# A vision tower in one kernel: the embedding stage unrolled with four tiles in flight, its normalised tokens kept by grid column, ten tiles normalised on GpSimd

## The chip, the cores and the metric

The kernel runs on one core of a Trainium2 chip. It is written instruction by instruction for each engine: TensorE (PE in the profile; PEld is its weight load), VectorE (DVE), ScalarE (ACT), GpSimd (POOL) and SyncE (SP, which starts most of the transfers). The engines run side by side, each in its own program order, and meet at semaphores. The time is the device time of one launch in microseconds (us), the median of several runs.

## The reference

```python
def reference(x, tok_W, latent_w, latent_b, Wd_w, Wd_b, out_w, out_b, w_gate, w_up, w_down):
    h = patches_of_16(x) @ tok_W                    # 64 images, 6 x 6 patches of 768 values, 256 channels
    n = layernorm(h)
    kv = n @ latent_w + latent_b                    # 72 values a token
    q = einsum('btc,hcl->bhtl', n, Wd_w) + Wd_b     # 16 heads
    p = softmax(causal(q @ kv.T / 4))
    h = h + concat_heads(p @ kv) @ out_w + out_b
    n = layernorm(h)
    g, u = bitlinear(n, w_gate), bitlinear(n, w_up) # activations in 8 bits, weights -1, 0, 1
    return h + bitlinear(square(relu(g)) * u, w_down)
```

There are 64 x 36 = 2304 tokens, 18 tiles of 128. Everything is float32; the kernel gets that accuracy by splitting a number into a high and a low part and multiplying three times (high by high, low by high, high by low).

## The kernel before

It has three stages, one after the other. The change is to the first; two lines of the second follow from it.

**First stage, embedding and first layer norm.** A tile is one grid column `w` (0 to 5) of one block `k` (0 to 2) of 128 rows of patches, t = 6k + w. For a tile, GpSimd copies the patch values in order (`xo`, L240), PE turns them (`x_transposes`, six 128x128 transposes, L395), ACT keeps the high part (`xT_hi`, L254) and DVE the low part (`xT_lo`, L300), PE multiplies with the embedding weights (18 matmuls, L408), and ACT copies the result into `h` (L262). DVE takes mean and variance (`stats` L311, `mv` L314), ACT the root (`std` L264), DVE the reciprocal (L316) and the normalised tile `xn` (L320). PE turns `xn` (two transposes, L419), ACT keeps the high part (`xnT_hi`, L267) and DVE the low part (`xnT_lo`, L324). `xo`, `xT`, `stats`, `mv`, `std`, `xn` and their PSUM banks exist twice.

The order on each engine is written out in `tower` and `step`: in the step of tile t an engine works first for tile t+1 (`has_next`), then for t (`has_tile`), then for t-1 (`has_last`). Tiles 2 to 5 and 8 to 11 run in a loop of two tiles a turn. `xnT` holds the tokens in image order, so a tile, one grid column, is written six elements apart (`column`). During the last seven tiles DVE also finds the ranges of the attention weights (`ranges`, L334 and others), whose result goes through PE twice (`most_turned`, L432, and `pow_spread`, L436), and ACT and DVE split the query weights (`wq_hi` L281, `wq_lo` L381). SP starts the loads; block 2 of x is asked for behind all small weights, in both versions.

**Second stage, attention**, in eight groups of 288 tokens (8 images), pipelined over three groups. The chunks of q (c = 0 to 8) and the keys (c = 9, `LC`) are six matmuls each (`q_chunk`, L621), read from `xnT`. ACT adds the bias and keeps the high part (`q_high`, L791; keys L795), DVE the low part (`q_low`, L898; keys L901). From the third group on, the key product is followed on PE by the output products of an older group (`output`, L711) with the scores (L646) between them; in the first three groups the scores follow the keys at once, and they wait for q to travel through a DMA and a copy on DVE (L912).

**Third stage, feed-forward**, is not touched.

## Time and profile before

| | |
|---|---|
| time before, median of 3 runs (lowest, highest) | 504.31 us (503.02, 504.45) |
| the profiled execution | 502.95 us, its span 501.0 us, TensorE clock granted 0.865 |
| first stage, up to the first product of attention | 0 to 103.0 us |
| attention stage | 103 to about 355 us |
| feed-forward stage | about 355 to 501 us |
| busy over the span | PE 72%, DVE 72%, ACT 55%, POOL 33% |

The span is from the first to the last instruction; the launch around it makes 1.95 us in the profiled execution. Busy shares are means over three stages with different limits, so they don't say what bounds the first. For that one reads the stage by itself: who waits for whom in it, and one tile in order of time. A matmul's row is longer than its share of PE, since matmuls overlap; distances between starts are what counts there.

### The profile page before, as it was taken

How to read it: one execution, taken by the hardware profiler on the slowest of the kernel's cores; microseconds unless marked ns; L12 is line 12 of the kernel's file. 1: busy time of each engine (PE TensorE's matmuls, PEld its weight loads, DVE VectorE, ACT ScalarE, POOL GpSimd, SP SyncE). 2: the span in 40 equal slices, each digit the busy share in tenths (PEclk: the TensorE clock that was granted, in tenths of full speed). 3: DMA queues.
4: the chain of work that ended last, by engine and by line, in shares of the span. 5: the costliest groups of instructions: out<-in, count | busy, mean ns of one | idle time of the engine just before them, and what ended most of it. 6: DMA issues, size and time to landing. Idle time of an engine off the chain costs nothing. (4 is left out here: it accounts for less than half of the span.)

```text
span 501.0 us, 9464 instructions
## 1 busy us (share of the span) xinstructions
PE 360.2 (72%) x3281; PEld 265.9 (53%) x3281; DVE 362.9 (72%) x798; ACT 276.0 (55%) x459; POOL 167.6 (33%) x153
## 2 busy tenths in 40 slices
PE   0987869376495989797979795877466665686564
PEld 0887768355384767585757483645323333343333
DVE  1378887755676877778695947566488989999972
ACT  2365455541846645647364636871446766766664
POOL 1755341020411423415070616201033434344441
PEclk9999898777878789899999887978875979978886
DMA  8951000021314232323333247330000000000000
GB/s 327 264 177 65 1 1 1 0 61 49 105 28 147 88 114 90 98 97 88 111 81 130 71 141 253 106 97 11 2 0 0 22 22 10 21 21 21 21 21 33
DMA packets 33403, 37.51 MB, mean 75 GB/s; under 512 B 7776, under 2 KB 32608, under 8 KB 32864
## 3 DMA queue, kind: packets, MB, share of 16 engines
q1 hardware_dynamic: 33088, 37.05, 23.2%
q8 instruction: 17, 0.28, 0.2%
q10 hardware_dynamic: 288, 0.10, 0.1%
q14 instruction: 10, 0.08, 0.1%
HBM read 13.55 MB, written 2.36 MB: 32 GB/s over the span
## 5 line engine op out<-in xcount | busy, mean ns | idle before, releaser
L1235 POOL TENSOR_TENSOR square<-relu 128x1024 f32<-128x1024 f32 x18 | 34.1, 1892 | 81.5 <-ACT relu L1267 81.5
L1056 POOL TENSOR_TENSOR e<-s,top 128x64 f32<-128x64 f32 (+4 forms) x40 | 21.8, 577 | 114.6 <-DVE top L941 114.6
L791 ACT ACTIVATE qp<-ps,qbias 128x288 f16<-128x288 f32 x72 | 35.9, 502 | 27.9 <-PE ps L621 27.4
L621 PE MATMUL ps<-xnT_hi,wq_hi 128*128 128x288 f16 (+1 forms) x144 | 44.6, 310 | 4.3 <-PEq L108 2.4
L711 PE MATMUL ps<-z_hi,ow_hi 128*128 128x288 f16 x144 | 43.5, 302 | 4.3 <-DVE z_lo L990 3.5
L240 POOL TENSOR_SCALAR xo<-xr 128x768 f32<-128x768 f32 x17 | 36.3, 2138 | 29.3 <-PE ps L395 29.3
L646 PE MATMUL ps<-kst,qt_memory 72*128 72x8 f16 (+3 forms) x768 | 33.0, 174 | 17.3 <-DVE qt_memory L912 17.2
L621 PE MATMUL ps<-xnT_lo,wq_hi 128*128 128x288 f16 (+1 forms) x144 | 44.5, 309 | 0.0
L898 DVE SCALAR_TENSOR_TENSOR qp<-ps,qbias,qp 128x288 f16<-128x288 f32 x72 | 35.6, 502 | 12.2 <-ACT qp L791 11.8
L621 PE MATMUL ps<-xnT_hi,wq_lo 128*128 128x288 f16 (+1 forms) x144 | 44.4, 308 | 0.0
L813 ACT COPY y<-ps 72x512 f32<-72x512 f32 x64 | 36.4, 577 | 12.8 <-PE ps L685 12.4
L711 PE MATMUL ps<-z_lo,ow_hi 128*128 128x288 f16 x144 | 43.4, 301 | 0.0
L711 PE MATMUL ps<-z_hi,ow_lo 128*128 128x288 f16 x144 | 43.3, 301 | 0.0
L683 PE MATMUL ps<-aT,v 108*72 108x512 f16 x64 | 26.1, 413 | 23.0 <-DVE aT L957 16.6
L408 PE MATMUL ps<-tokw_hi,xT_hi 128*128 128x256 f32 x108 | 35.1, 325 | 10.1 <-DVE xT_lo L300 10.1
L646 PEld LDWEIGHTS ps<-kst,qt_memory 72*128 72x128 f16 x768 | 29.6, 99 | 21.4 <-issue 16.8
L987 DVE CAST z_hi<-z 128x864 f16<-128x864 f32 x24 | 33.4, 1407 | 2.5 <-DMA z<-y 2.5
L883 ACT ACTIVATE outT<-ps,obias,out_scale 128x288 f32<-128x288 f32 (+1 forms) x16 | 9.4, 587 | 45.5 <-PE ps L711 45.5
L1060 POOL TENSOR_TENSOR z_lo<-z,z_hi 128x1728 f16<-128x1728 f32 (+1 forms) x8 | 26.3, 3289 | 23.4 <-DVE z_hi L987 23.4
L912 DVE COPY qt_memory<-qT_memory 72x1024 f16<-72x1024 f16 x64 | 22.2, 417 | 16.3 <-DMA qT_memory<-qp 16.3
L408 PE MATMUL ps<-tokw_lo,xT_hi 128*128 128x256 f32 x108 | 33.1, 307 | 0.0
L408 PE MATMUL ps<-tokw_hi,xT_lo 128*128 128x256 f32 x108 | 33.1, 306 | 0.0
(169 smaller groups left out, 1046.5 us busy)
## 6 DMA issues: line engine op xcount, KB each, us to landing
qT_memory<-qp SPq DMA_DIRECT2D x72, 144.0 KB
z<-y SPq DMA_DIRECT2D x72, 144.0 KB
xr<-in_x_dram SPq DMA_DIRECT2D x2, 2304.0 KB, 11.7
xr<-in_x_dram SPq DMA_DIRECT2D x2, 1152.0 KB, 8.8
out_dram<-h SPq DMA_DIRECT2D x18, 128.0 KB, 1.7
wd<-in_L_attn_Wd_w_dram SPq DMA_DIRECT2D x2, 576.0 KB
z<-in_L_attn_out_w_dram SPq DMA_DIRECT2D x9, 128.0 KB
qT_memory<-in_L_ffn_w_gate_dram SPq DMA_DIRECT2D x1, 1024.0 KB, 5.4
```

The lines of the kernel that those rows point to most:

```text
L240: pool.tensor_scalar(xo[:, t % 2, :].rearrange("p (a r) -> p a r", r=RUN), xr[:, k % 2, :, w, :], 1.0, None, ALU.mult).then_inc(x_ordered, 1)
L408: mm = pe.matmul(ps[:, 4 + u, 0:C], a[:, u, c, :], wt[:, c, :], start=(c == 0 and n == 0), stop=(c == FC - 1 and n == 2))
L621: mm = pe.matmul(ps[0:m, Q_BANKS[c % 3], 0:GT], w, xt[:, kc, bass.ds(g * GT, GT)], start=(n == 0), stop=(n == 3 * KC - 1))
L646: mm = pe.matmul(dst, rows, keys, start=(part == 0), stop=(part == 2))
L683: pe.matmul(ps[0:L, Y_BANKS[b], :].rearrange("p (h j t) -> p j h t", j=NJ, t=T8), v[:, i, :], aT[:, n, b * NJ * P:(b + 1) * NJ * P], start ...
L711: mm = pe.matmul(ps[:, m, 0:GT], w[:, c, m * P:(m + 1) * P], zz[:, c, :], start=(n == 0), stop=(n == 3 * LC - 1))
L791: nc.scalar.activation(qp[:, c, 0, :], ps[:, Q_BANKS[c % 3], 0:GT], ACT.Identity, bias=qbias[:, c:c + 1]).then_inc(q_hi, 1)
L813: nc.scalar.copy(y[:, :, i * TOK:i * TOK + NJ * T8], ps[0:L, Y_BANKS[i % 2], :].rearrange("p (h t) -> p h t", h=H)).then_inc(y_kept, 1)
L898: dve.scalar_tensor_tensor(out=qp[:, c, 1, :], in0=ps[:, Q_BANKS[c % 3], 0:GT], scalar=qbias[:, c:c + 1], in1=qp[:, c, 0, :], op0=ALU.add, ...
L987: dve.tensor_copy(z_hi[:, part, :], z[:, part, :]).then_inc(z_hi_done, 1)
L1060: pool.tensor_tensor(z_lo[:, z_dve(g):LC, :], z[:, z_dve(g):LC, :], z_hi[:, z_dve(g):LC, :], ALU.subtract).then_inc(z_lo_pool, 1)
L1235: pool.tensor_tensor(square[:, 1 - j, :], relu[:, :], relu[:, :], ALU.mult).then_inc(square_done, 1)
```

## The change

The first stage is written out in full, 21 steps (`STEPS`) for 18 tiles. In step s PE multiplies tile s, turns x of tile s+2 and turns `xn` of tile s-2; ACT and DVE take tile s+1's `xT`, tile s-1's statistics and tile s-3's `xnT`; GpSimd orders tile s+3. From tile 8 on (`DVE_NORMS`) GpSimd makes `xn`. The range instructions lie in steps 8 to 14 (the largest one split in two), the query weights are split in four halves in steps 15 to 18. `xnT` is kept with the grid column as an outer index, so a tile is one unbroken run of 128 tokens for each half of the channels. For that, `q_chunk` reads six runs of 48 tokens for a q chunk, whose PSUM result is then in column order and is read back in token order by `q_high` and `q_low` (`by_row`, steps of 48 elements); for the keys the matmul itself reads in token order, each element 384 elements from the one before. The embedding weights are loaded on ACT's queue instead of SP's.

```diff
-        xnT_hi = sb("xnT_hi", [P, KC, TOKENS], F16)
+        xnT_hi = sb("xnT_hi", [P, KC, GRID, BLOCKS * P], F16)
...
+            STEPS = range(TILES + 3)
+            DVE_NORMS = 8
+            W_PARTS = 2 * KC
...
+            def kept(xnT, t):
+                k, w = divmod(t, GRID)
+                return xnT[:, :, w, k * P:(k + 1) * P]
...
             def _(pool):
...
+                for t in range(3):
+                    reorder(t)
+                for s in STEPS:
+                    if tile_in(s + 3):
+                        reorder(s + 3)
+                    t = s - 1
+                    if tile_in(t) and t >= DVE_NORMS:
+                        u = t % 2
+                        pool.wait_ge(rstd_done, t + 1)
+                        pool.wait_ge(xn_transposed, t - 1)
+                        pool.tensor_scalar(xn[:, u, :], tile_of(t), mv[:, u, 0:1], rstd[:, u:u + 1], ALU.subtract, ALU.mult).then_inc(normed, 1)
...
             def _(act):
                 act.dma_start(ident[:, :], consts[:, 0:P]).then_inc(consts_in, 16)
+                act.dma_start(tokw[:, :, :], tok_w.rearrange("(c p) n -> p c n", p=P)).then_inc(tokw_in, 16)
...
+                x_high(0)
+                for s in STEPS:
+                    t = s - 1
+                    if tile_in(t):
                         act.wait_ge(embedded, t + 1)
+                        nc.scalar.copy(tile_of(t), ps[:, 4 + t % 2, 0:C]).then_inc(h_kept, 1)
+                    if tile_in(s + 1):
+                        x_high(s + 1)
+                    if tile_in(t):
                         act.wait_ge(mv_done, t + 1)
...
+                    t = s - 3
+                    if tile_in(t):
+                        act.wait_ge(xn_transposed, t + 1)
+                        nc.scalar.copy(kept(xnT_hi, t), ps[:, 6 + t % 2, 0:C].rearrange("p (k t) -> p k t", k=KC)).then_inc(xn_hi, 1)
+                    n = s - 15
+                    if 0 <= n < W_PARTS:
+                        act.wait_ge(prep, 16)
...
             def _(dve):
...
+                x_low(0)
+                for s in STEPS:
+                    t = s - 1
+                    if tile_in(t):
+                        u = t % 2
+                        dve.wait_ge(h_kept, t + 1)
+                        dve.bn_stats(stats[:, u, :], tile_of(t)).then_inc(stats_done, 1)
...
+                        dve.bn_aggr(mv[:, u, :], stats[:, u, :]).then_inc(mv_done, 1)
+                    if tile_in(s + 1):
+                        x_low(s + 1)
+                    if tile_in(t):
+                        dve.wait_ge(std_done, t + 1)
+                        dve.reciprocal(rstd[:, u:u + 1], std[:, u:u + 1]).then_inc(rstd_done, 1)
+                    if tile_in(t) and t < DVE_NORMS:
...
+                    ranges(s)
+                    t = s - 3
+                    if tile_in(t):
+                        dve.wait_ge(xn_hi, t + 1)
+                        dve.tensor_tensor(kept(xnT_lo, t), ps[:, 6 + t % 2, 0:C].rearrange("p (k t) -> p k t", k=KC),
+                                          kept(xnT_hi, t), ALU.subtract).then_inc(xn_split, 1)
+                    if 0 <= s - 15 <= W_PARTS:
+                        weights_low(s - 15)
...
             def _(pe):
...
+                    if tile_in(s + 2):
+                        x_transposes(s + 2)
+                    t = s - 2
+                    if tile_in(t):
+                        pe.wait_ge(normed, t + 1)
...
+                    if s == 11:
+                        pe.wait_ge(prep, 10)
+                        pe.wait_ge(xn_split, 9)
+                        pe.transpose(ps[0:3, 6, C:C + P], most[:, 0:3], ident[:, :]).then_inc(most_turned, 1)
...
+            def by_row(q):
+
+                return q.rearrange("p (w r) -> p r w", w=GRID)
...
-                            mm = pe.matmul(ps[0:m, Q_BANKS[c % 3], 0:GT], w, xt[:, kc, bass.ds(g * GT, GT)],
+                            tokens = xt[:, kc, :, bass.ds(g * (GT // GRID), GT // GRID)]
+                            if c == LC:
+                                tokens = tokens.rearrange("p w r -> p r w")
+                            mm = pe.matmul(ps[0:m, Q_BANKS[c % 3], 0:GT], w, tokens,
...
-                        nc.scalar.activation(qp[:, c, 0, :], ps[:, Q_BANKS[c % 3], 0:GT], ACT.Identity, bias=qbias[:, c:c + 1]).then_inc(q_hi, 1)
+                        nc.scalar.activation(qp[:, c, 0, :].rearrange("p (r w) -> p r w", w=GRID), by_row(ps[:, Q_BANKS[c % 3], 0:GT]), ACT.Identity, bias=qbias[:, c:c + 1]).then_inc(q_hi, 1)
```

On DVE, one tile of the loop in the first stage read before (the low part of x for the next tile, then everything of this tile, then the last tile's `xnT_lo`):

```order
L300 TENSOR_TENSOR xT_lo<-ps,xT_hi 128x768
L311 ISA
L311 BN_STATS stats<-h 128x6
L314 BN_AGGR mv<-stats 128x2
L316 RECIPROCAL rstd<-std 128x1
L320 TENSOR_SCALAR xn<-h,mv,rstd 128x256
L324 ISA
L324 TENSOR_TENSOR xnT_lo<-ps,xnT_hi 128x2x128
```

and reads now, in step 9 (`most` is a range instruction, line numbers are those of the changed kernel):

```order
L365 BN_STATS stats<-h 128x6
L369 BN_AGGR mv<-stats 128x2
L298 TENSOR_TENSOR xT_lo<-ps,xT_hi 128x768
L374 RECIPROCAL rstd<-std 128x1
L302 TENSOR_REDUCE most<-wd 128x1
L384 TENSOR_TENSOR xnT_lo<-ps,xnT_hi 128x2x128
```

The low part of x now lies between the variance and the reciprocal that waits for ACT's root, and `xn` has left DVE.

On GpSimd the first stage was 19 instructions of one kind after the four constants; the changed kernel has, from the third row of `xo` on:

```order
L224 TENSOR_SCALAR xo<-xr 128x768 x12
L237 TENSOR_SCALAR xn<-h,mv,rstd 128x256
L224 TENSOR_SCALAR xo<-xr 128x768
L237 TENSOR_SCALAR xn<-h,mv,rstd 128x256
L224 TENSOR_SCALAR xo<-xr 128x768
L237 TENSOR_SCALAR xn<-h,mv,rstd 128x256
L224 TENSOR_SCALAR xo<-xr 128x768
L237 TENSOR_SCALAR xn<-h,mv,rstd 128x256
L224 TENSOR_SCALAR xo<-xr 128x768
L237 TENSOR_SCALAR xn<-h,mv,rstd 128x256
L224 TENSOR_SCALAR xo<-xr 128x768
L237 TENSOR_SCALAR xn<-h,mv,rstd 128x256 x5
```

Five orderings alternate with normalisations, and five normalisations stand alone at the end.

## Rows read from the trace of the kernel before

**Rows 1.** First stage: us, busy us of PE, PEld, DVE, ACT, POOL; clock, DMA.
```profile
13.00:102.50 89.50, 68.24 (x471) 63.20 (x471) 66.38 (x130) 45.98 (x76) 36.19 (x17) 0.91 0.23 68
```

**Rows 2.** Waits of the first stage, 13 to 103 us: total us, times, longest.
```profile
ACT std L264 <- DVE mv L314: 30.1, 17, 4.0
...
PE ps L432 <- DVE most L343: 2.8, 1, 2.8
```

**Rows 3.** One tile of the first stage on DVE: start us, us, instruction.
```profile
60.95 1.08 DVE L300 TENSOR_TENSOR xT_lo<-ps,xT_hi 128x768 fp32r<-128x768 f32 x1
61.95 0.41 DVE L311 BATCH_NORM_STATS2 stats<-h 128x6 f32 x1
62.46 0.18 DVE L314 BATCH_NORM_AGGREGATE mv<-stats 128x2 f32<-128x6 f32 x1
63.01 0.16 DVE L316 RECIPROCAL rstd<-std 128x1 f32<-128x1 f32 x1 [0.36 <-ACT std L264]
63.30 0.41 DVE L320 TENSOR_SCALAR xn<-h,mv,rstd 128x256 f32 x1
64.05 1.03 DVE L324 TENSOR_TENSOR xnT_lo<-ps,xnT_hi 128x256 f32 x1 [0.34 <-ACT xnT_hi L267]
64.79 1.07 DVE L300 TENSOR_TENSOR xT_lo<-ps,xT_hi 128x768 fp32r<-128x768 f32 x1
```

**Rows 4.** Order of time on PE, the second tile's products to the third's.
```profile
21.52 0.36 PE L408 MATMUL ps<-tokw_hi,xT_hi 128*128 128x256 f32 x1
...
23.98 0.82 PE L395 MATMUL ps<-ident,xo 128*128 128x128 f32 x6
24.58 0.38 PE L408 MATMUL ps<-tokw_hi,xT_hi 128*128 128x256 f32 x1
```

**Rows 5.** Groups by shape, 0 to 115 us: busy us, mean ns, idle before.
```profile
L240 POOL TENSOR_SCALAR xo<-xr 128x768 f32<-128x768 f32 x17 | 36.3, 2138 | 29.3 <-PE ps L395 29.3
...
L281 ACT ACTIVATE wq_hi<-wd,shrink 128x1152 f16<-128x1152 f32 x2 | 4.8, 2399 | 0.0
...
L381 DVE SCALAR_TENSOR_TENSOR wq_lo<-wd,shrink,wq_hi 128x1152 f16<-128x1152 f32 x2 | 4.6, 2278 | 2.0 <-ACT wq_hi L281 2.0
...
L334 DVE TENSOR_REDUCE most<-wd 128x1 f32<-128x1152 f32 x2 | 2.6, 1299 | 0.0
```

**Rows 6.** Clock in one stretch of the first stage, same columns as rows 1.
```profile
54.00:59.00 5.00, 4.87 (x28) 4.87 (x29) 3.60 (x9) 2.40 (x5) 0.32 (x1) 0.66 0.01 2
```

**Rows 7.** Order of time on DVE and PE, where the first stage ends.
```profile
101.68 1.01 DVE L324 TENSOR_TENSOR xnT_lo<-ps,xnT_hi 128x256 f16<-128x256 f32 x1 [0.28 <-ACT xnT_hi L267]
...
103.02 0.40 PE L621 MATMUL ps<-xnT_hi,wq_hi 128*128 128x288 f16 x1 [2.42 <-PEq L108]
```

**Rows 8.** Groups by shape in the attention stage, 180 to 330 us.
```profile
L791 ACT ACTIVATE qp<-ps,qbias 128x288 f16<-128x288 f32 x37 | 18.6, 504 | 6.9 <-PE ps L621 6.5
L898 DVE SCALAR_TENSOR_TENSOR qp<-ps,qbias,qp 128x288 f16<-128x288 f32 x38 | 18.6, 498 | 1.2 <-ACT qp L791 1.1
...
L883 ACT ACTIVATE outT<-ps,obias,out_scale 128x288 f32 x8 | 4.7, 591 | 26.5 <-PE ps L711 26.5
...
L1056 POOL TENSOR_TENSOR e<-s,top 128x256 f32<-128x256 f32 x5 | 4.5, 902 | 0.0
```

**Rows 9.** Order of time on PE, key product and output product of one group.
```profile
234.20 0.29 PE L621 MATMUL ps<-xnT_lo,lat_hi 128*72 x1
234.32 0.29 PE L621 MATMUL ps<-xnT_hi,lat_lo 128*72 x1
234.94 0.30 PE L711 MATMUL ps<-z_hi,ow_hi 128*128 128x288 f16 x1 [0.33 <-DVE qp L898]
```

**Rows 10.** Waits of PE, 112 to 180 us.
```profile
PE ps L646 <- DVE qt_memory L912: 15.7, 3, 5.6
```

**Rows 11.** Order of time, a DVE copy and a GpSimd instruction side by side.
```profile
226.25 3.46 POOL L1060 TENSOR_TENSOR z_lo<-z,z_hi 128x1728 f16<-128x1728 f32 x1
...
226.37 3.80 DVE L987 CAST z_hi<-z 128x864 f16<-128x864 f32 x1
```

More of the change, by code:

```diff
@@ L117, in vit_tower @@
             lat = sb("lat", [P, KC, L], F32, one)
-            most = sb("most", [P, 4], F32, one)
+            most = sb("most", [P, 5], F32, one)
             bias_most = sb("bias_most", [P, 2], F32, one)
@@ L165, in vit_tower @@
             block = one.enter_context(nc.Block())
-            def tower(eng, first, step, weights=None):
-                first()
-                for k in range(BLOCKS - 1):
-                    for w in range(2):
-                        step(k, w, w, k > 0 or w > 0, True, True)
-                        if k == BLOCKS - 2 and weights:
-                            weights(w)
-                    with eng.Fori(1, GRID // 2) as pair:
-                        for u in range(2):
-                            step(k, 2 * pair + u, u, True, True, True)
-                for w in range(GRID):
-                    step(BLOCKS - 1, w, w % 2, True, True, w < GRID - 1)
-                    if weights:
-                        weights(2 + w)
-                step(BLOCKS - 1, GRID, 0, True, False, False)
@@ L265, in step @@
-                    if has_last:
-                        act.wait_ge(xn_transposed, t)
-                        nc.scalar.copy(column(xnT_hi, k, w), ps[:, 7 - u, 0:C].rearrange("p (k t) -> p k t", k=KC)).then_inc(xn_hi, 1)
-                act.wait_ge(memsets, 2)
-                def weights(part):
-                    if part < 5:
-                        return
-                    kc = part - 5
-                    act.wait_ge(prep, 14)
-                    if kc == KC:
+                        if t >= 2:
+                            act.wait_ge(rstd_done, t - 1)
@@ L284, in _ @@
-                tower(act, lambda: x_high(0, 0), step, weights)
             @block.vector
@@ L385, in _, with weights_low @@
-                tower(dve, lambda: x_low(0, 0), step, weights)
+                def weights_low(n):
+                    dve.wait_ge(w_hi_done, n + 1)
+                    if n < W_PARTS:
+                        kc, m, src = wd_part(n)
+                        dve.scalar_tensor_tensor(out=wq_lo[:, kc].rearrange("p c l h -> p (c l) h")[:, m, :], in0=src,
+                                                 scalar=shrink[:, 0:1], in1=wq_hi[:, kc].rearrange("p c l h -> p (c l) h")[:, m, :],
+                                                 op0=ALU.mult, op1=ALU.subtract).then_inc(w_split, 1)
+                        return
+                    for k in range(KC):
+                        ins = dve.scalar_tensor_tensor(out=lat_lo[:, k, :].rearrange("p (l c) -> p l c", l=8),
+                                                       in0=lat[:, k, :].rearrange("p (c l) -> p l c", l=8), scalar=shrink[:, 1:2],
+                                                       in1=lat_hi[:, k, :].rearrange("p (l c) -> p l c", l=8),
+                                                       op0=ALU.mult, op1=ALU.subtract)
+                    ins.then_inc(w_split, 1)
@@ L436, in weights @@
+                    if s == 13:
+                        pe.wait_ge(prep, 14)
+                        pe.wait_ge(xn_split, 11)
                         pe.matmul(ps[:, 6, C:C + 3], ones[0:3, :], pow_diag[:, :], start=True, stop=True).then_inc(pow_spread, 1)
-                tower(pe, lambda: None, step, weights)
         with ExitStack() as two:
```

228 lines of the change are left out of this document (95 added, 133 removed).

## The prediction

> **What bounds the kernel now.** I first took the first stage alone. From 13 to 102.5 us PE and DVE are busy for nearly the same time, 68.2 and 66.4 of 89.5 us, at a granted clock of 0.91 [rows 1]. Neither is full, so a chain across engines sets the pace. The list of waits names it: ACT's root waits for DVE's variance, 30.1 us in 17 times, and once PE sits 2.8 us behind the range instructions [rows 2]. The order of time on DVE then shows the ring for one tile: 3.84 us from one `xT_lo` to the next. In it DVE waits 0.36 us for ACT's root and 0.34 us for `xnT_hi`; and the low part of x for the next tile can't start until the last tile's `xnT_lo`, which takes 1.03 us for 256 elements although 768 elements of `xT_lo` take 1.08 [rows 3]. PE without a wait needs less than the ring: from the first product of one tile to that of the next 3.06 us, of which the six transposes take 0.60 [rows 4]. So each tile loses 0.8 us to the ring, and the tiles with range or weight work lose more: the stage ends at 103.02 us [rows 7].
>
> **Ring and write pattern.** The new order puts `xT_lo` between variance and reciprocal, so the root is ready when DVE asks for it, and x of a tile is turned a whole step before its product. `xnT` is written in one run; I price `xnT_lo` at 0.40 us from start to start, by the 288 elements of `q_low` (0.50 us a row, whose end overlaps the next) [rows 8], against 0.74 us now [rows 3]. A DVE step is then 1.00 (`xT_lo`) + 0.51 + 0.25 (statistics) + 0.20 + 0.45 (`xn`) + 0.40 = 2.8 us, under PE's 3.06. PE sets the pace. I take 3.1 us a tile for PE. Price of GpSimd's `xn`: a GpSimd instruction of 256 elements took 0.90 us [rows 8]; an ordering takes 2.14 us [rows 5], together 3.04, just under 3.1. If it were 0.3 us dearer, the five tiles that have both would cost 1.5 us.
>
> The second tile's product starts at 21.52 us in both, [rows 4] since what lies ahead of it (x, the embedding weights, the first tile) is the same work; the embedding weights now share the DMA engines with x instead of going ahead, and the half of x that comes last has the same bytes ahead of it as before. Then 16 steps of 3.1 are 49.6; the last product has no transposes ahead of it, less 0.6; it takes 18 x 0.12 = 2.2 (an unbroken matmul every 0.12 us [rows 9]). That ends at 72.7 us.
>
> **What DVE still does to PE.** From tile 8 on DVE has no `xn`, 2.36 us a step, but steps 8, 9 and 10 add 1.25, 1.25 and 0.8 + 1.25 us (a 1152-element reduction took 1.30 [rows 5], whose end overlaps the next; four tiny ones at 0.2 each, by the reciprocal in rows 3). Against 3.1 DVE falls behind by 0.8, 1.3, 2.6 us. In step 11 it has 1.25 + 0.35 more, and PE, after `xn` of tile 9, waits for exactly these before `most_turned`. DVE is through 6.6 us after PE ended tile 10, PE is there after 3.9: a wait of 2.7, of which I count 2.5. All later tiles' products are queued behind it. The two later returns (`prep` in steps 12 and 14) come back within PE's step. **Clock**: in 54 to 59 us the granted clock was 0.66 with PE busy nearly all the time [rows 6], which is 3.3 us at 1.2 GHz, or 1.7 us lost. I count one such stretch. So the last product ends at 72.7 + 2.5 + 1.7 = 76.9.
>
> **The end of the stage.** From there: copy of h 0.4, statistics to reciprocal 1.06 by the distance in rows 3, then ACT's last half of `wq_hi` (2.40 us for the whole) and DVE's last half of `wq_lo` (2.28) [rows 5] follow one another, 1.2 + 1.15, and `xnT_lo`, `lat_lo`, `xnT_lo` 0.4 + 0.6 + 0.4; with small waits 5.8 us. GpSimd's last `xn` and its transposes hide behind the weights. The step to the next stage was 0.33 us [rows 7], 0.4 with rounding. Attention starts at 83.1 instead of 103.0 us: **19.9 us gained**. Bounds: with neither the stall nor the slow clock 24.1; with `xn` 0.6 us longer on eight tiles (a DVE step of 3.4, so 8 x 0.3 = 2.4 lost), two more slow stretches (3.4) and the dearer GpSimd price (1.5), 12.6.
>
> **What attention pays.** Three things are read in another pattern, 72 times each on ACT and DVE, 48 times on PE.
> - `q_high` and `q_low` read PSUM in steps. The nearest row is ACT's L883, which already reads 288 PSUM elements six apart: 0.591 us against 0.504 for the unbroken L791 [rows 8], and it has a second per-partition operand besides. At most 0.09 us; I take 0, for both engines. The other end is the price of stepping through SBUF: `wq_lo` takes 2.28 us for 1152 elements that lie 288 bytes apart, the reduction 1.30 [rows 5], so 0.85 ns an element, 0.24 us a read.
> - The q products read six runs of 48: taken at 0.
> - The key products read element by element, 768 bytes apart. An unbroken one takes 0.12 us from start to start [rows 9]. No row shows PE stepping. Below: 0. Above: ACT's 2.40 us for 1152 stepped elements [rows 5] is 2.08 ns each; 288 of them 0.60, so 0.48 more a product. I take DVE's 0.85 ns more, 0.245 us, 1.47 for six. In the five groups where output follows at once this is on PE's path, less the 0.33 us that PE waits there anyway [rows 9]: 5 x 1.14 = **5.7 us lost** (upper end 5 x 2.55 = 12.8). In the first three groups it hides under the wait for q, 15.7 us in three [rows 10].
>
> **A rule against the change.** The traced copies that step through SBUF pay about double per element, 2.08 ns on ACT [rows 5]. The Trainium skill (Advanced Engine Details and Errata, SBUF Cachelines) says that SBUF is fast only if at least two accesses fall on one 16-byte line; the key products don't have this. By that rule, at the row's full price, the key products cost the upper end; the third rival below works it out from the rows.
>
> **Sum.** 502.95 (the profiled execution) - 19.9 + 5.7 = 488.8; the median of the runs shown is 1.36 above that execution, so **490 us**.
>
> **Rivals.**
> - *Stepping costs PE nothing*: 504.3 - 19.9 = 484. For it: L883's stepping costs at most 0.09 us. Against: that is PSUM, the keys are in SBUF. 0.17.
> - *GpSimd and DVE stop each other.* A DVE copy of 864 elements stood 3.80 us beside a GpSimd instruction of 3.46, and both ended nearly together [rows 11]. GpSimd would be busy nearly all of each 3.1 us from tile 8, and 2.1 of them before. The Trainium skill (SBUF, two separate sides) calls the shared port a lock for the whole instruction. Against: before tile 8 DVE's `xn` comes just as an ordering ends. If it fell into the next and waited half of it, 1.1 us, DVE's step would be 3.9 us on eight tiles, 6.4 us lost: 504.3 - 19.9 + 5.7 + 6.4 = 496. 0.13.
> - *Each key element costs 2.08 ns*: 504.3 - 19.9 + 12.8 = 497. For it: both stepping rows have the same absolute price on two engines. 0.2.
> - *Slower: the PSUM reads of q pay the SBUF price.* Nine reads a group on DVE at 0.24 are 2.2 us, eight groups 17.6, in the half of the group where PE waits for DVE (`xT` banks come back only through `q_low`): 504.3 - 19.9 + 5.7 + 17.6 = 508. It decides from 0.2 us a read on. Against: L883. 0.06.
> - *The stage doesn't speed up*, since another ring takes over (GpSimd's `xo` needs PE's transposes of two tiles ago, PE needs `xo`): 2.13 + 0.9 + 0.9 a tile would be 3.9 as now. The ring has two steps of slack in the new order. With the key price 505 to 510. 0.04.
>
> My forecast has 0.4. **Range** 482 to 500: it holds the forecast, the free keys, the dear keys and the lock; out of it are the slow ends. A measurement tells about 0.3% (1.5 us). The first four cases are faster, 0.9; the slower rival has 0.06; the last splits between the same and slower: faster 0.9, same 0.03, slower 0.07.
>
> **What would show it.** Right: PE starts the first product of attention at about 83 us; PE's starts of tiles 3 to 8 lie 3.1 us apart; one PE wait of 2 to 3 us behind `most`; `xnT_lo` near 0.45 us; q reads still at 0.50 us; key products 0.35 to 0.4 us apart, and little wait after them. Wrong: DVE's `xn` at over 0.8 us, GpSimd's `xn` over 1.2 us, `q_low` over 0.6 us, or a third x block that lands after step 9.

## The result and the profile after

The changed kernel took 507.64 us (median of 20 runs, 504.90 to 509.87) beside 505.42 us for the kernel before on the same chip (20 runs, 503.02 to 509.20): a ratio of 1.0042, 95% interval 1.0022 to 1.0063. It is slower by 0.4%, which is the same within 2%, where 490 us and 3% faster were forecast. The profiled execution took 507.21 us, its span 505.3 us at a granted clock of 0.843.

So the first thing to read is where some 18 us went. Two stretches of the changed kernel, the first stage and attention (from, to, length; busy us of PE, PEld, DVE, ACT, POOL; granted clock, DMA share, GB/s):

```profile
13.00:89.50 76.50, 59.96 (x465) 58.09 (x465) 52.87 (x125) 37.85 (x79) 46.24 (x26) 0.94 0.27 79
89.99:359.12 269.13, 227.90 (x2306) 161.32 (x2307) 174.46 (x409) 138.29 (x255) 76.38 (x89) 0.82 0.30 92
```

The attention stage of the kernel before:

```profile
103.02:355.29 252.27, 202.06 (x2307) 155.40 (x2307) 175.31 (x409) 137.57 (x255) 75.09 (x89) 0.88 0.31 98
```

The first stage ends 13.0 us earlier (89.99 instead of 103.02 [rows 7]), not 19.9. Attention is 16.9 us longer, not 5.7. In it PE is busy 25.8 us longer with the same matmuls (2306 and 2307 in the two traces), DVE and ACT are not, and the granted clock is 0.82 instead of 0.88. Feed-forward, whose code is the same, takes 146.2 us, 0.5 more.

**The first stage.** What PE and ACT wait for in it, 13 to 90 us of the changed kernel (us in total, times, longest):

```profile
ACT tokw_hi L245 <- DMA tokw<-in_L_tok_W_dram: 14.2, 1, 14.2
...
ACT std L267 <- DVE mv L369: 8.7, 7, 2.3
...
PE ps L416 <- DVE xT_lo L298: 7.4, 1, 7.4
...
PE ps L431 <- POOL xn L237: 5.1, 2, 3.0
...
PE ps L436 <- DVE xnT_lo L384: 2.4, 1, 2.4
```

The ring of before is gone: the root's wait of 30.1 us in 17 times [rows 2] is 8.7 in 7, and the wait at the range instructions, 2.8 us in [rows 2], is 2.4 (PE L436; the last thing that it waits for there is now `xnT_lo`). New is a wait of 7.4 us on PE at its first product. Behind it stands the first line of this list, ACT's wait for the embedding weights (`tokw`), as the order of time shows:

```profile
17.72 1.47 ACT L245 CAST tokw_hi<-tokw 128x1536 fp32r<-128x1536 f32 x1 [14.18 <-DMA tokw<-in_L_tok_W_dram]
...
21.99 0.55 PE L416 MATMUL ps<-tokw_hi,xT_hi 128*128 128x256 f32 x1 [7.41 <-DVE xT_lo L298]
...
26.40 0.37 PE L416 MATMUL ps<-tokw_hi,xT_hi 128*128 128x256 f32 x1
```

ACT splits the embedding weights only at 17.72 us, because they arrive only then; DVE's low part follows, and the first product starts at 21.99, the second tile's at 26.40 where before it started at 21.52 [rows 4]. The DMA rows say the same (issues, KB, us from issue to landing), first of the changed kernel, then of the kernel before:

```profile
tokw<-in_L_tok_W_dram ACTq DMA_DIRECT2D x1, 768.0 KB, 16.5
```

```profile
tokw<-in_L_tok_W_dram SPq DMA_DIRECT2D x1, 768.0 KB, 5.3
```

From there the order works as forecast. DVE in one step of the changed kernel:

```profile
45.24 0.96 DVE L298 TENSOR_TENSOR xT_lo<-ps,xT_hi 128x768 fp32r<-128x768 f32 x1 [0.44 <-ACT xT_hi L253]
...
46.31 0.43 DVE L379 TENSOR_SCALAR xn<-h,mv,rstd 128x256 f32<-128x256 f32 x1
46.66 0.41 DVE L384 TENSOR_TENSOR xnT_lo<-ps,xnT_hi 128x256 f16<-128x256 f32 x1
...
48.27 0.96 DVE L298 TENSOR_TENSOR xT_lo<-ps,xT_hi 128x768 fp32r<-128x768 f32 x1 [0.44 <-ACT xT_hi L253]
```

A step is 3.03 us (45.24 to 48.27) instead of the ring's 3.84 [rows 3], and it is PE's: DVE itself waits 0.44 us in it. `xnT_lo` takes 0.41 us instead of 1.03.

**The tail.** Where the first stage ends, in order of time on ACT, DVE, POOL and PE:

```profile
81.09 0.38 PE L431 MATMUL ps<-ident,xn 128*128 128x128 f32 x2
...
82.24 1.32 ACT L276 ACTIVATE wq_hi<-wd,shrink 128x576 f16<-128x576 f32 x1
...
83.47 0.36 ACT L260 COPY h<-ps 128x256 f32<-128x256 f32 x1
83.60 1.25 DVE L348 SCALAR_TENSOR_TENSOR wq_lo<-wd,shrink,wq_hi 128x576 f16<-128x576 f32 x1 [0.80 <-ACT wq_hi L276]
...
86.03 1.22 POOL L237 TENSOR_SCALAR xn<-h,mv,rstd 128x256 f32<-128x256 f32 x1 [2.42 <-DVE rstd L374]
...
87.31 0.69 PE L431 MATMUL ps<-ident,xn 128*128 128x128 f32 x2 [2.96 <-POOL xn L237]
...
89.99 0.40 PE L630 MATMUL ps<-xnT_hi,wq_hi 128*128 128x288 f16 x1 [2.00 <-PEq L108]
```

The last product is through when the transposes start, at 81.09. The last tile's h is copied only at 83.47, behind half of `wq_hi`, and its statistics wait again behind half of `wq_lo`. From 81.09 to 89.99 it is 8.9 us; forecast were 6.2.

**Attention.** The key products of one group, in order of time on PE:

```profile
198.15 0.66 PE L630 MATMUL ps<-xnT_hi,lat_hi 128*72 x1
198.63 0.66 PE L630 MATMUL ps<-xnT_lo,lat_hi 128*72 x1
...
201.06 0.42 PE L720 MATMUL ps<-z_hi,ow_hi 128*128 128x288 f16 x1
```

They start 0.485 us apart instead of 0.12 [rows 9], and the 0.33 us that PE waited before the output product there is gone. That is 6 x 0.365 - 0.33 = 1.86 us a group, 9.3 in the five groups where the output follows at once. It is an estimate against products at full clock: in three of these five groups of the kernel before the keys ran at 1.2 GHz, 0.24 us apart, and there stepping added less. The q reads kept their price, as groups by shape from 160 to 330 us show (busy us, mean ns, idle before); they answer to 504 and 498 ns in [rows 8]:

```profile
L907 DVE SCALAR_TENSOR_TENSOR qp<-ps,qbias,qp 128x288 f16<-128x288 f32 x42 | 20.8, 498 | 4.4 <-ACT qp L800 4.3
L800 ACT ACTIVATE qp<-ps,qbias 128x288 f16<-128x288 f32 x41 | 20.7, 505 | 10.9 <-PE ps L630 10.6
```

The first and the last of four groups of the changed kernel that follow on one another, each from a wait of PE for `aT` to that of the next group (columns as in the first fence):

```profile
164.19:193.58 29.39, 26.19 (x282) 18.85 (x283) 20.61 (x50) 15.00 (x30) 9.25 (x11) 0.87 0.30 92
...
254.98:285.69 30.71, 27.40 (x282) 19.34 (x283) 20.59 (x50) 15.09 (x30) 9.24 (x11) 0.83 0.29 86
```

and the first and the last of the same four groups of the kernel before:

```profile
177.12:204.36 27.24, 23.90 (x283) 18.52 (x283) 20.66 (x50) 14.98 (x30) 9.23 (x11) 0.94 0.33 99
...
258.23:284.85 26.62, 22.36 (x283) 17.36 (x283) 20.58 (x50) 14.99 (x30) 9.23 (x11) 0.99 0.33 100
```

The four groups from 164.19 to 285.69 took 121.5 us, 30.4 each; before, those from 177.12 to 284.85 took 107.7, 26.9 each. Of the 3.45 us more, the products' own 1.86 are little more than half. The rest goes with the clock, 0.83 to 0.87 instead of 0.94 to 1.00. Short windows show where. In the changed kernel PE waits 2.37 us for `aT`, up to 193.58 us; within that wait the clock falls to its lower level, 1.2 GHz, and stays there until the key products and more are done:

```profile
192.88:203.12 10.24, 9.54 (x39) 5.37 (x40) 5.81 (x15) 5.00 (x11) 2.91 (x5) 0.50 0.37 106
```

Before, the same wait (2.36 us, ended at 204.36) was followed by some 3.4 us at 1.2 GHz (a mean of 0.58 over 4 us):

```profile
205.00:209.00 4.00, 4.00 (x27) 3.08 (x25) 3.29 (x8) 2.88 (x6) 2.75 (x5) 0.58 0.42 112
209.00:231.00 22.00, 19.05 (x254) 15.01 (x252) 16.32 (x38) 11.93 (x24) 6.49 (x7) 1.00 0.32 101
```

Two of the four groups before had no such stretch at all, behind the same wait of 2.37 us (clock 1.00 and 0.99). An unbroken key product of the kernel before started every 0.12 us at full clock (at 233.7 us) and every 0.24 us at 1.2 GHz (at 207.7 us), so where PE has work without a gap, half of a slow stretch is lost: by this estimate 1.7 us of 3.4, and at most 5 us of 10. The stepping key products themselves don't run slower there (0.485 us apart at 198 us, at 1.2 GHz, and 0.48 apart from 118.53 to 120.95 us, at full clock); the unbroken products around them do.

### The profile page after: what moved, and what is told of

Read it like the earlier page. It is cut to its first block and busy times, and to the rows that moved or that the text cites. A ratio compares the mean times of both kernels' runs of the same rounds, so it can differ in the third digit from the quotient of the medians.

```text
span 505.3 us, 9369 instructions
## 1 busy us (share of the span) xinstructions
PE 378.2 (75%) x3281; PEld 267.0 (53%) x3281; DVE 347.0 (69%) x792; ACT 267.2 (53%) x461; POOL 180.9 (36%) x163
## 3 DMA queue, kind: packets, MB, share of 16 engines
HBM read 13.55 MB, written 2.36 MB: 31 GB/s over the span
## 5 line engine op out<-in xcount | busy, mean ns | idle before, releaser
L720 PE MATMUL ps<-z_hi,ow_hi 128*128 128x288 f16 x144 | 46.0, 319 | 5.0 <-DVE z_lo L999 4.9
L630 PE MATMUL ps<-xnT_hi,wq_hi 128*128 128x288 f16 (+1 forms) x144 | 46.3, 321 | 3.8 <-PEq L108 2.0
L630 PE MATMUL ps<-xnT_lo,wq_hi 128*128 128x288 f16 (+1 forms) x144 | 46.3, 321 | 0.0
L630 PE MATMUL ps<-xnT_hi,wq_lo 128*128 128x288 f16 (+1 forms) x144 | 46.1, 320 | 0.0
L720 PE MATMUL ps<-z_lo,ow_hi 128*128 128x288 f16 x144 | 46.0, 320 | 0.0
L720 PE MATMUL ps<-z_hi,ow_lo 128*128 128x288 f16 x144 | 45.5, 316 | 0.0
L966 DVE COPY aT<-ps 108x1024 f16<-108x1024 f16 x24 | 16.4, 683 | 33.6 <-PE ps L674 33.6
L416 PE MATMUL ps<-tokw_hi,xT_hi 128*128 128x256 f32 x108 | 33.3, 309 | 7.4 <-DVE xT_lo L298 7.4
L1075 POOL TENSOR_TENSOR a<-e,rtotal 128x64 f32<-128x64 f32 (+4 forms) x40 | 23.9, 628 | 27.0 <-DVE rtotal L962 27.0
L996 DVE CAST z_hi<-z 128x864 f16<-128x864 f32 x24 | 30.6, 1289 | 3.6 <-DMA z<-y 3.6
```

Of the source, the lines that this page charges most:

```text
L416: mm = pe.matmul(ps[:, 4 + u, 0:C], a[:, u, c, :], wt[:, c, :], start=(c == 0 and n == 0), stop=(c == FC - 1 and n == 2))
L630: mm = pe.matmul(ps[0:m, Q_BANKS[c % 3], 0:GT], w, tokens, start=(n == 0), stop=(n == 3 * KC - 1))
L720: mm = pe.matmul(ps[:, m, 0:GT], w[:, c, m * P:(m + 1) * P], zz[:, c, :], start=(n == 0), stop=(n == 3 * LC - 1))
L996: dve.tensor_copy(z_hi[:, part, :], z[:, part, :]).then_inc(z_hi_done, 1)
```

## The experiments

Each ratio is to the kernel before, measured beside it, with its 95% interval. The first two undo one part of the change each, the third both, and the fourth puts one part alone into the kernel before.

**The embedding weights first, on SyncE's queue.**

```diff
+                sp.dma_start(tokw[:, :, :], tok_w.rearrange("(c p) n -> p c n", p=P)).then_inc(tokw_in, 16)
                 for half in range(2):
...
-                act.dma_start(tokw[:, :, :], tok_w.rearrange("(c p) n -> p c n", p=P)).then_inc(tokw_in, 16)
```

> The changed kernel, with the embedding weights asked for on SP's queue ahead of x again, as in the kernel before. Theory A (the embedding weights come late because on ACT's queue they share the DMA engines with x and the attention weights asked for meanwhile): the first product moves from 22.0 us back to about 16.5, and attention starts at 84 to 85 us instead of 90.0; the whole is 4.5 to 5.5 us faster than the changed kernel, about 0.993 of the kernel before (502). Theory B (PE was bound later in the stage, by the range instructions and GpSimd, and the late weights are absorbed): the first product moves, the start of attention by under 2 us, ratio 1.00.

Measured: 501.05 us, 0.990 (0.9865 to 0.9935). The first product starts at 16.11 us, attention at 83.26, where 83.1 were forecast, and it lasts 268.07 us. So the late weights cost 6.7 us, more than the 5 to 6 expected. That the start of attention then agrees with the forecast is luck in part: the last embedding product is through at 74.4 us instead of 76.9, and the tail takes 8.9 us instead of 6.2.

**The keys' elements unbroken.** The key matmul reads six runs like q's, and ACT and DVE put the tokens in order when they read PSUM.

```diff
-                            if c == LC:
-                                tokens = tokens.rearrange("p w r -> p r w")
...
-                        nc.scalar.activation(kst[:, :, 0:2, :],
...
+                        for copy in range(2):
+                            ins = nc.scalar.activation(kst[:, :, copy, :].rearrange("p i (r w) -> p i r w", w=GRID),
+                                                       ps[0:L, Q_BANKS[c % 3], 0:GT].rearrange("p (w i r) -> p i r w", w=GRID, i=G),
```

> The changed kernel, with the key products reading unbroken runs of 48 as the q products do; the token order is made when ACT and DVE read the result from PSUM, for which ACT needs two instructions instead of one. Theory A (stepping through SBUF makes each key product 0.485 us instead of 0.12, and the longer low clock after it is its consequence): a group of the pipelined ones takes 27 us again instead of 29.4 to 31.5, attention takes 253 us instead of 269, ratio to before 0.975 (492). Theory B (the clock fell for another reason, the products cost only their own time): attention takes 269 - 8 = 261 us or more, ratio 0.99 (500).

Measured: 490.10 us, 0.9669 (0.9616 to 0.9722). Attention lasts 252.25 us, as long as before the change, at a clock of 0.89. The order of time on PE of this kernel:

```profile
249.12 0.29 PE L628 MATMUL ps<-xnT_hi,lat_hi 128*72 x1
249.26 0.28 PE L628 MATMUL ps<-xnT_lo,lat_hi 128*72 x1
```

The key products are 0.12 to 0.14 us apart again (the next starts at 249.38). ACT's two copies take 505 ns each, 1.0 us instead of 0.74 a group, and nothing waits for that. The pattern of one operand in 6 of the 60 q and key matmuls of a group was the whole 16.9 us.

**Both repairs.** The two edits together.

> Both edits together: embedding weights first, key products unbroken. If the two causes are all that stands between the forecast and the result, attention starts at 84.5 us and takes 253 us, and the time is 0.965 of before, 486 to 488 us. If the parts share a cause, it is no faster than the better of the two alone (0.975).

Measured: 484.16 us, 0.9568 (0.951 to 0.9625); attention from 84.06 to 335.71 us. The two repairs add up: 6.7 and 16.9 us from 505.3 give 481.7, and the span is 482.7. That is 2 us less than the 486 to 488 expected.

**The stepping keys alone, in the kernel before.** The kernel before keeps its order, its layout and its q; only the key matmul reads elements 768 bytes apart. The keys are made from other tokens than the reference's.

```diff
-                            mm = pe.matmul(ps[0:m, Q_BANKS[c % 3], 0:GT], w, xt[:, kc, bass.ds(g * GT, GT)],
+                            tokens = xt[:, kc, bass.ds(g * GT, GT)]
+                            if c == LC:
+                                tokens = xt[:, kc, :].rearrange("p (w r) -> p r w", w=GRID)[:, bass.ds(g * (GT // GRID), GT // GRID), :]
+                            mm = pe.matmul(ps[0:m, Q_BANKS[c % 3], 0:GT], w, tokens,
```

> The kernel before, with the key products alone changed: each element read 768 bytes from the one before, as in the changed kernel (the keys are then those of other tokens, so the output is another). Theory A (stepping is the price): key products 0.485 us from start to start in the first stage's old surroundings too, the pipelined groups 2 to 4.5 us longer each, the whole 12 to 17 us slower, ratio 1.024 to 1.034, with more of the stage at the low clock. Theory B (it is something else of the change, such as the PSUM reads by steps or the earlier start): ratio below 1.01.

Measured: 521.54 us, 1.0305 (1.0252 to 1.0358). Attention lasts 269.55 us, 17.3 more than before and the same as in the changed kernel. The new order of the first stage has no part in attention's loss.

**The same PE time, unbroken.** In the kernel before each key matmul is issued four times over, so six become twenty-four; each pass starts its sums anew. That is 18 x 0.12 = 2.2 us more of matmul a group, as much as stepping adds, but in the unbroken pattern.

```diff
-                        for high_w, xt in ((True, xnT_hi), (True, xnT_lo), (False, xnT_hi)):
+                    for kc, high_w, xt, n in [(kc, hw, xt, 3 * kc + i) for _ in range(4 if c == LC else 1) for kc in range(KC)
+                                              for i, (hw, xt) in enumerate(((True, xnT_hi), (True, xnT_lo), (False, xnT_hi)))]:
```

> The kernel before, with the six key products of a group done four times over with unbroken reads: 24 matmuls every 0.12 us, about as long on PE (2.9 us) as six stepping ones (2.91 us), the same output. Theory A (the low clock lasts longer because a stepping product moves few columns through PE in its time): 2.2 us more a group on PE, but no longer stretches at 1.2 GHz in the pipelined groups; those take 28.8 to 29.2 us and the whole about 12 us more, ratio 1.02 to 1.026, clearly less than with stepping keys (1.030). Theory B (any longer PE work in that place moves the group and brings the low clock): the same groups of 30.7 us as with stepping keys, and the same ratio.

Measured: 515.18 us, 1.0162 (1.0105 to 1.0219), less than the 1.02 to 1.026 expected and clearly less than with stepping keys (1.0252 to 1.0358). Attention lasts 263.53 us, 11.3 more, of which (2.16 - 0.33) x 5 = 9.2 are the products in five groups and 2.1 stay unexplained. One group of this kernel:

```profile
235.78:264.73 28.95, 25.64 (x300) 20.20 (x301) 20.59 (x50) 15.07 (x30) 9.23 (x11) 0.95 0.30 92
```

and of the one with stepping keys:

```profile
235.07:265.77 30.70, 27.39 (x282) 19.00 (x283) 20.58 (x50) 15.07 (x30) 9.24 (x11) 0.89 0.29 86
```

Both are the kernel before with 2.2 us more of key products. The stepping one is 1.75 us a group longer, at a clock of 0.89 instead of 0.95. Both have 3.4 us at 1.2 GHz around the end of the wait for `aT`. The stepping one has a second such stretch; its key products run from 239.06 to 241.97 us, mostly at full clock, and the clock falls at their end:

```profile
238.42:241.82 3.40, 3.40 (x17) 1.36 (x16) 0.72 (x2) 1.50 (x3) 1.46 (x4) 1.00 0.40 101
241.84:245.25 3.41, 3.41 (x15) 2.03 (x14) 2.30 (x7) 2.50 (x6) 0.00 (x0) 0.50 0.51 177
```

In the other the clock is 1.00 from 238.75 us, through its key products, to the end of the group. Half of 3.4 us is 1.7, about the difference of 1.75. So the second stretch at 1.2 GHz goes with the pattern, not with the added length. In the changed kernel's group above the slow time was one stretch of 10 us, here it is two of 3.4. What in the pattern brings the clock down is not shown.

**What a step costs.** One profiled run of the changed kernel with the weights first, in which each group's key matmul reads another pattern and the reads of PSUM are not mended (so the keys are those of other tokens or out of order): in groups 0, 1, 2 elements 4, 8, 16 bytes apart; in group 3 pairs of neighbours, each pair 768 bytes from the last; in the others runs of four.

```diff
+                            if c == LC and isinstance(g, int) and g < 3:
+                                flat = xt[:, kc].rearrange("p w r -> p (w r)")
+                                step = (2, 4, 8)[g]
+                                tokens = flat[:, 0:step * GT].rearrange("p (n o) -> p n o", o=step)[:, :, 0]
+                            elif c == LC and isinstance(g, int) and g == 3:
+                                tokens = tokens.rearrange("p w (a b) -> p a w b", b=2)
+                            elif c == LC:
+                                tokens = tokens.rearrange("p w (a b) -> p a w b", b=4)
```

> One look, at durations alone: the changed kernel with the embedding weights first and the key products reading in five patterns by group (the keys are other tokens', or in another order). Elements 4 bytes apart in group 0, 8 bytes in group 1, 16 bytes in group 2, pairs of neighbours with a hop of 768 bytes between pairs in group 3, runs of four in groups 4 to 7. If the price of 1.69 ns an element is one per hop over a small unit, the pairs take half of it, 0.24 us a product, runs of four no more than 0.12, and 4 and 8 bytes apart less than 16. If any pattern that isn't unbroken has the price, all take 0.485.

Measured, in order of time on PE, two neighbours of the six products of a group for 4, 8 and 16 bytes; the last product with pairs and what follows it; and two with runs of four, of group 6. All of these ran at full clock:

```profile
91.84 0.29 PE L636 MATMUL ps<-xnT_lo,lat_hi 128*72 128x288 f16 x1
91.97 0.29 PE L636 MATMUL ps<-xnT_hi,lat_lo 128*72 128x288 f16 x1
...
111.91 0.43 PE L636 MATMUL ps<-xnT_lo,lat_hi 128*72 128x288 f16 x1
112.17 0.43 PE L636 MATMUL ps<-xnT_hi,lat_lo 128*72 128x288 f16 x1
...
135.24 0.69 PE L636 MATMUL ps<-xnT_lo,lat_hi 128*72 128x288 f16 x1
135.75 0.69 PE L636 MATMUL ps<-xnT_hi,lat_lo 128*72 128x288 f16 x1
...
162.07 0.42 PE L636 MATMUL ps<-xnT_hi,lat_lo 128*72 128x288 f16 x1
162.32 0.30 PE L726 MATMUL ps<-z_hi,ow_hi 128*128 128x288 f16 x1
...
241.70 0.28 PE L636 MATMUL ps<-xnT_lo,lat_hi 128*72 x1
241.82 0.28 PE L636 MATMUL ps<-xnT_hi,lat_lo 128*72 x1
```

The distances are 0.13, 0.26, 0.51, 0.25 and 0.12 us. They follow one price: 288 elements touch 72, 144, 288, 144 and 72 pieces of 16 bytes, and over the five distances of a group a piece costs 1.76 ns (8 and 16 bytes). At 72 pieces that is 0.126 us, which an unbroken product takes anyway. For the pairs only the last distance is a measure (0.25 us, 1.7 ns a piece): the earlier ones lay at 1.2 GHz, where an unbroken product takes 0.24 as well. The keys 768 bytes apart are 288 pieces: 0.485 us, 1.68 ns each. The Trainium skill (Advanced Engine Details and Errata, SBUF Cachelines) says that at least two hits on a 16-byte line are needed to absorb the latency of the memory. These matmuls agree that one hit is too few (0.51 us), and two weren't enough for full speed either: with elements 8 bytes apart, two to a line, a product took twice the unbroken time at full clock.

**The new order alone.** Weights first, the new order of the first stage, but `xnT` in image order, and q and keys read as before.

```diff
-        xnT_hi = sb("xnT_hi", [P, KC, GRID, BLOCKS * P], F16)
+        xnT_hi = sb("xnT_hi", [P, KC, TOKENS], F16)
...
-                return xnT[:, :, w, k * P:(k + 1) * P]
+                return xnT[:, :, k * P * GRID:(k + 1) * P * GRID].rearrange("p c (t w) -> p c t w", w=GRID)[:, :, :, w]
```

> The changed kernel with the embedding weights first and with the tokens kept in image order as before (written six apart, all reads in attention unbroken): the new order of the first stage without the new layout. Theory A (the ring was what the order broke; the layout is a small part): attention starts within 2 us of 84 us, DVE's low parts of xn at 0.74 from start to start, and the time is within 0.5% of the version that has both repairs, 0.957 to 0.962. Theory B (the layout carries the gain): PE waits for DVE on most tiles, attention starts at 90 us or later, ratio 0.97 or more.

Measured: 490.30 us, 0.9713 (0.9653 to 0.9773); attention from 88.10 to 340.01. Of the 19 us that the first stage can gain (103.02 to 84.06), the order gives 15 and the layout 4. `xnT_hi` and `xnT_lo` are back at 1.02 us each, PE waits 3.9 us at the ranges instead of 2.4, and 6.6 us instead of 5.4 before it turns the last two tiles' `xn`. Neither theory had this: the start lies 4 us behind Theory A's and 2 ahead of Theory B's.

**All normalisations on DVE.** `DVE_NORMS = 18` instead of 8, in the version with both repairs.

> Embedding weights first, key products unbroken, and all 18 tiles normalised on DVE (none on GpSimd). Theory A (GpSimd's 1.23 us and its place in the chain cost more than DVE's 0.42): PE's last two waits for xn (2.2 and 3.0 us) get about 1 us shorter each, but DVE has 0.42 more in the crowded steps 8 to 12; the start of attention moves by under 1.5 us either way, ratio 0.955 to 0.960. Theory B (the move to GpSimd is needed, as DVE is full there): PE waits 3 to 4 us more for DVE in steps 10 to 12 and the start moves to 87 us or later.

Measured: 485.84 us, 0.958 (0.9531 to 0.963), attention from 85.56. Moving ten tiles to GpSimd is worth 1.5 us in the profile and can't be told apart in the time.

**Why the weights were late.** In the changed kernel, SyncE waits for the weights before it asks for block 1 of x and what is behind it; the weights stay on ACT's queue.

```diff
+                sp.wait_ge(tokw_in, 16)
                 for k in range(1, BLOCKS):
```

> The changed kernel with one wait added on SyncE: block 1 of x, and everything that is asked for behind it, is asked for only when the embedding weights have arrived. The weights themselves stay on ACT's queue, asked for at the same moment as before. Theory A (in the changed kernel the weights, 768 KB, landed 16.5 us after they were asked for because they shared the DMA engines with block 1 of x, which was asked for behind block 0 and moves as many bytes again): without block 1 beside them they land after 8 to 12 us, the first product starts at 16.5 to 17.5 us instead of 21.99, attention starts at 84 to 85.5 us instead of 89.99, and the time is 0.987 to 0.993 of the kernel before. Theory B (ACT's queue is itself slow for this transfer): the weights still land at 15 us or later, the first product starts at 21 us or later, block 1 arrives late besides, and the time is 1.00 to 1.02 of the kernel before.

Measured: 500.38 us, 0.989 (0.9842 to 0.9938). The DMA row and the order of time on PE of this kernel:

```profile
tokw<-in_L_tok_W_dram ACTq DMA_DIRECT2D x1, 768.0 KB, 10.2
...
16.38 0.55 PE L417 MATMUL ps<-tokw_hi,xT_hi 128*128 128x256 f32 x1 [1.82 <-DVE xT_lo L299]
```

The same transfer on the same queue lands after 10.2 us instead of 16.5, and attention starts at 83.92, once block 1 and what follows it are not beside it. ACT's queue (q10) is not slow; the weights lost the DMA engines. The edit holds back the query weights too, but in the changed kernel the transfers from 8 to 14 us (queue, packets, MB, share of the 16 engines) are the end of block 0, block 1 and the embedding weights:

```profile
q1 hardware_dynamic: 161, 2.42, 95.1%
q10 hardware_dynamic: 160, 0.16, 7.8%
```

161 packets of 2.42 MB are 15 KB each, and the query weights move in pieces of 288 bytes. These 6 us went almost wholly to x, and mostly to block 1, whose first tile GpSimd ordered only at 32.35 us. The last 0.57 MB of ACT's queue moved from 14 us on beside the query weights; what they added is not separated.

**x first, then the weights, then block 1.** Both repairs, with the weights' request behind the two halves of block 0.

> The version with both repairs (weights on SyncE's queue, keys' elements unbroken), but with the two halves of block 0 of x ahead of the weights, and block 1 behind them. Theory A (what matters is only that block 1 stays behind the weights; x first lets the transposes begin early, and the weights, 768 KB at the rate of the first loads, land about 4 us after x): the first product starts within 1 us of the other order, and the time is 0.953 to 0.96 of the kernel before, the same as that version within 1.5 us. Theory B (the weights are the last thing that the first product waits for whenever x goes ahead, and they land 3 us or more later than with the weights ahead): attention starts at 86.5 us or later, and the time is 0.962 or more.

Measured: 484.07 us, 0.9599 (0.9547 to 0.965); the first product starts at 16.20 us instead of 16.34, attention at 83.58. The order within the first 3 MB is free; what matters is that the weights stand ahead of block 1.

**Both repairs again**, unchanged, on the chip of the two runs above.

> The version with both repairs once more, unchanged, to have its time on the same chip as the two others: 0.953 to 0.961 of the kernel before, attention starting at 84 us and ending at 335.5 to 336.5 us. If its ratio came out above 0.965, the two repairs would be worth less than the first measurement said.

Measured: 485.03 us, 0.9577 (0.9534 to 0.9621), attention from 83.59 to 338.47. The time is as expected, but in the profiled execution attention ended 2 us later than expected: it lasted 254.88 us, 3.2 more than in the first profile of this version. So 3 us between two attention stages can be chance.

**The query weights one step earlier.** Both repairs, with the weights' halves in steps 14 to 17.

```diff
-                    n = s - 15
+                    n = s - 14
...
-                    if 0 <= s - 15 <= W_PARTS:
-                        weights_low(s - 15)
+                    if 0 <= s - 14 <= W_PARTS:
+                        weights_low(s - 14)
```

> The version with both repairs, with the query weights' four halves (and the latent weights) one step earlier, in steps 14 to 17 instead of 15 to 18. Theory A (the tail from the last embedding product to attention took 8.9 us instead of the 6.2 forecast because three halves of the weights, 1.3 us on ACT and then 1.25 us on DVE each, stand in line with the statistics of the last tiles: ACT's copy of h, DVE's statistics, ACT's root): one such half falls beside PE's work on the last tiles instead, attention starts at 81.3 to 82.7 us instead of 84.06, and the time is 0.950 to 0.957 of the kernel before. Theory B (the tail is set by the last tiles' own chain through GpSimd's normalisation of 1.23 us and PE's transposes, and the weights hide in it): attention starts at 83.7 to 84.5 us as before, 0.955 to 0.96.

Measured: 487.01 us, 0.9666 (0.9613 to 0.9718), attention from 83.99 to 334.63 us. It doesn't help: the start is Theory B's, and the ratio lies above both theories' ranges. The order of time shows why:

```profile
77.04 1.33 ACT L276 ACTIVATE wq_hi<-wd,shrink 128x576 f16<-128x576 f32 x1
...
78.27 0.37 ACT L260 COPY h<-ps 128x256 f32<-128x256 f32 x1
78.40 1.25 DVE L348 SCALAR_TENSOR_TENSOR wq_lo<-wd,shrink,wq_hi 128x576 f16<-128x576 f32 x1 [0.81 <-ACT wq_hi L276]
...
79.58 0.41 DVE L365 BATCH_NORM_STATS2 stats<-h 128x6 f32<-128x256 f32 x1
```

A half still stands ahead of the last tile's h on ACT, and one ahead of its statistics on DVE; another now stands ahead of the last tile's `xT_lo`, for which PE waits 1.1 us before its last product. So the shift put other halves into the same places, and it can't tell the weight work from the last tile's own chain. The median is 2 us above that of both repairs, which the intervals hardly separate: the six runs reach from 482.42 to 490.03 us, and without the longest their median is 484.8. Whether a copy of h ahead of `wq_hi` would help wasn't tried.

## Why the prediction was wrong

The sum was 502.95 - 19.9 + 5.7. The same sum from the traces, span to span, is 501.0 - 13.0 + 16.9 + 0.5 = 505.4, and the span is 505.3. Step by step:

- **Start of the first stage: failed.** "What lies ahead of it is the same work ... the half of x that comes last has the same bytes ahead of it as before" counted bytes ahead of x and never asked what the weights now have beside them. Block 1 of x is asked for right behind block 0, and shares the DMA engines with the weights; the second tile's product came at 26.40 instead of 21.5, 4.9 us late. The run with block 1 held back shows that this was the cause.
- **PE's pace: right.** Forecast 3.1 us a tile, measured 3.03; `xnT_lo` 0.33 us from start to start at 0.41 long, forecast 0.40; stall at the ranges 2.4, forecast 2.5; a stretch of low clock right behind it, from 63.2 to 66.6 us. The stall's size owes something to luck: the backlog of 0.8, 1.3 and 2.6 us doesn't follow from the forecast's own terms (2.36 + 1.25 - 3.1 is 0.5, then 1.0 and 2.3, and step 8 still has tile 7's `xn` on DVE). From the second tile's product to the end of the last one it took 54.7 us, forecast 55.4.
- **GpSimd's `xn`: 1.23 us, forecast 0.90.** With the ordering 3.32 us a tile instead of 3.04. No PE wait of the loop's middle goes back to it; it lengthened the tail.
- **The tail: mis-sized**, 8.9 us for 6.2. The forecast laid one half of the weights end to end with the last tile's chain and took GpSimd's last `xn` as hidden. In the trace the last tile's h stands behind a half on ACT, its statistics behind a half on DVE, and `xn` (1.22) and its transposes come after. A shift by one step didn't repair it, since halves stood in the same places again. What would shorten the tail is open.
- **q's PSUM reads at nothing: right**, 505 and 498 ns.
- **The key products: mis-sized, and the larger miss.** I took 0.245 us more a product from DVE's 0.85 ns; it was 0.365 more, so 9.3 us instead of 5.7. A product took 0.485 us, halfway between my 0.365 and the third rival's 0.60. The 0.85 ns came from two DVE instructions that differ in more than the step (a product with a second operand, 2.28 us, and a reduction, 1.30). And the word "more" was a mistake: as the run on steps shows (four elements to a piece 0.13 us, two 0.26, one 0.51), the pieces' time takes the place of the unbroken time where it is longer and isn't added to it.
- **The clock in attention: missing.** No term and no rival counted what a longer, slower product does to the stretches at 1.2 GHz. It goes with the remaining 16.9 - 9.3 = 7.6 us, a size that is as rough as the 9.3. The slow stretches were there to be seen before (3.4 us behind the long wait in two of the four groups). That more of them come with stepping and not with as much unbroken work, as the pair of runs in the kernel before showed, I could not have read from the trace before.
- **The rivals.** The lock between GpSimd and DVE didn't come: `xn` on DVE took 0.43 us. But it was hardly put to the test, as `xn` lay beside an ordering for some 0.3 us at most (at 46.31 us, beside an ordering from 44.46 to 46.59). The third rival had the direction of the key price, the rival that ends slower named another mechanism, the q reads, and the last rival's 505 to 510 holds the measured time only by chance: the stage did speed up, by 13 us. What came was my forecast with four terms more: 488.8 + 6.9 (first stage: start 4.9, loop -0.7, tail 2.7) + 3.6 (keys) + 7.6 (clock) + 0.5 (feed-forward) = 507.4, beside 507.21 of the profiled execution.

The change had 19 us to give. It gave 13, and a reading pattern in one line of another stage took 17.

## What to carry to other kernels

Price a strided matmul operand by the 16-byte pieces it touches (here 1.7 ns each, and the same at both levels of the clock) and hold that against the product's unbroken time; where the order has to be mended somewhere, mend it in the read of PSUM, which cost nothing here on ACT and DVE. When a transfer moves to another queue, ask not only what is ahead of it but what now runs beside it: a load that gates the start belongs ahead of the bulk that isn't due yet. And where PE is near its limit, extra PE time can bring back more than itself through the clock: look at the low stretches of the trace before, and count what lies inside them.

## What the runs showed of the hardware

- A matmul whose moving operand steps through SBUF was paced by 16-byte pieces: 1.68 to 1.76 ns a piece, with 768 bytes between elements the same at 1.2 and at 2.4 GHz (0.485 and 0.48 us). At full clock two 2-byte elements a piece were not enough for full speed (0.25 us for 0.12), four were (0.13).
- Stepping matmuls kept the clock down longer than the same time of unbroken ones: 0.89 and 30.70 us a group against 0.95 and 28.95. After a wait of 2.4 us the changed kernel was at 1.2 GHz for 10 us on end, with the stepping keys inside; the kernel before with the same keys was there twice for 3.4 us, and with unbroken keys for 3.4 us or not at all.
- ACT and DVE read 288 PSUM elements in steps of 48 in 505 and 498 ns, as unbroken ones; their writes of 256 two-byte elements to SBUF 12 bytes apart took 1.02 us against 0.36 and 0.41 unbroken.
- A transfer asked for at 1.18 us on one queue was held up by one that the other queue was asked for later, at 1.65: 768 KB took 5.3 us ahead of x on x's own queue, 10.2 on a queue beside block 0 of x (2.3 MB) and 16.5 beside block 0, block 1 and the first of the query weights. How they share is not shown beyond that.
